# Cross-attention and a scan: keys, queries and values two batches ahead, and tile 0 reading the common probabilities

### Which function is being tuned?

```python
x  = _layernorm(builder_state, g1, beta1)          # 4 batches a core, T = 256, H = 256
base_n = _layernorm(base_state, g1, beta1)
x = residual + _mha(x, base_n, ...)                # 8 heads of 32, softmax over 256 keys
residual = x
U = (_layernorm(x, g2, beta2) @ W_in.T + b_in) @ Bmat
def step(s, u_t):
    s = silu(s @ A.T) + u_t                        # S = 64; one step for each of the 256 positions
    return (s, s)
x = residual + einsum('tbs,sh->bth', states, Cmat)
return x + (program_probs.mean(axis=1) @ W_prog.T + b_prog)[:, None, :]
```

### What was edited?

Keys and queries get a buffer for each batch instead of two in turn. TensorE's order is written out: the transposes and projections of a batch now come up to two batches ahead of its scores, so after the queries of batch 3 only `project_values(3)` and `setup(2)` are left of the projections. ScalarE's and VectorE's orders follow. The first queries of batch 3 lose their path: `values_first` reads `probs_exp` for all batches, two batches at a time, and runs for batches 2 and 3 behind the last exponentials. The inputs of batch 0 are both normalised on VectorE. The loads of `packed` and `prob_in` go behind those of all batches. One matmul more is in `raise_clock`, and the values of tile 2 begin one part later in the scan.

```diff
-        qT = [sb(f"qT{i}", [P, NG, T]) for i in range(2)]
-        kT = [sb(f"kT{i}", [P, NG, T]) for i in range(2)]
+        qT = [sb(f"qT{i}", [P, NG, T]) for i in range(B)]
+        kT = [sb(f"kT{i}", [P, NG, T]) for i in range(B)]
...
+        singles = [("context", 0), ("x", 0), ("keys", 0), ("queries", 0), ("values", 0), ("context", 1), ("keys", 1), ("x", 1),
+                   ("turned", 0), ("queries", 1),
+                   ("context", 2), ("values", 1), ("x", 2), ("turned", 1), ("keys", 2), ("setup", 0), ("queries", 2),
+                   ("context", 3), ("values", 2), ("turned", 2), ("x", 3), ("keys", 3), ("setup", 1), ("turned", 3),
+                   ("queries", 3),
+                   ("values", 3), ("turned", 4), ("setup", 2), ("first values", 0),
+                   ("turned", 5), ("turned", 6), ("turned", 7)]
+        in_second = singles.index(("turned", 5))
+
+        def bank_number(what, n):
+            i = singles.index((what, n))
+            return i % 2 if i < in_second else 1
 
         def bank_of(what, n):
-            return bank[singles.index((what, n)) % 2]
+            return bank[bank_number(what, n)]
+
+        def bank_before(what, n):
+
+            i = singles.index((what, n))
+            same = [one for one in singles[:i] if bank_number(*one) == bank_number(what, n)]
+            return same[-1] if same else None
...
-                if b == 1:
-                    sp.dma_start(packed[:], pack).then_inc(pack_in, 16)
-                    sp.dma_start(prob_in[:], probs.rearrange("b (p c) s -> p b (c s)", p=P)).then_inc(progs_in, 16)
+            sp.dma_start(packed[:], pack).then_inc(pack_in, 16)
+            sp.dma_start(prob_in[:], probs.rearrange("b (p c) s -> p b (c s)", p=P)).then_inc(progs_in, 16)
...
-                normalise(c_in, b, 2, c_rstd[b], c_normed[b])
                 if b:
+                    normalise(c_in, b, 2, c_rstd[b], c_normed[b])
...
             context(0)
             keys(0)
-            for s in range(B):
-                if s < B - 1:
-                    context(s + 1)
-                else:
-                    first_exponentials()
-                if s:
-                    exponentials(s - 1, 1)
-                if s < B - 1:
-                    states(s + 1)
-                keep_values(s)
-                if s < B - 1:
-                    keys(s + 1)
-                else:
-                    keep_first()
-                if s == 0:
-                    setup_input()
+            keep_values(0)
+            context(1)
+            keys(1)
+            states(1)
+            queries(1)
+            context(2)
+            keep_values(1)
+            exponentials(0, 0)
+            states(2)
+            keys(2)
+            setup_input()
+            queries(2)
+            context(3)
+            exponentials(0, 1)
+            keep_values(2)
+            states(3)
+            keys(3)
+            exponentials(1, 0)
+            queries(3)
+            exponentials(1, 1)
+            keep_values(3)
+            for s in range(2, B):
                 exponentials(s, 0)
-                if s < B - 1:
-                    queries(s + 1)
-            exponentials(B - 1, 1)
+                exponentials(s, 1)
...
+            def normalise(src, first, rstd, done):
+                dve.wait_ge(rstd, 1)
+                for c in range(NC):
+                    m = first + c
+                    last = dve.tensor_scalar(src[:, 0, c], src[:, 0, c], mv1[:, 0, m, 0:1], rstd1[:, 0, m:m + 1],
+                                             ALU.subtract, ALU.mult)
+                last.then_inc(done, 1)
+
             context_statistics(0)
             state_statistics(0)
-            dve.wait_ge(x_rstd[0], 1)
-            for c in range(NC):
-                last = dve.tensor_scalar(x_in[:, 0, c], x_in[:, 0, c], mv1[:, 0, c, 0:1], rstd1[:, 0, c:c + 1],
-                                         ALU.subtract, ALU.mult)
-            last.then_inc(x_normed[0], 1)
-            context_statistics(1)
+            normalise(c_in, 2, c_rstd[0], c_normed[0])
+            normalise(x_in, 0, x_rstd[0], x_normed[0])
             dve.wait_ge(vecs_in, 16)
             dve.wait_ge(xT_psum, 1)
             for k in range(NG):
                 last = dve.tensor_scalar(xnT[0][:, k], bank_of("x", 0)[:, k], g1[:, k:k + 1], beta1[:, k:k + 1],
                                          ALU.mult, ALU.add)
             last.then_inc(xT_done, 1)
+            context_statistics(1)
+            state_statistics(1)
             dve.wait_ge(q_psum, 1)
             for g in range(NG):
                 last = dve.tensor_scalar(qT[0][:, g], bank_of("queries", 0)[:, g], bq[:, g:g + 1], None, ALU.add)
             last.then_inc(q_done, 1)
-            state_statistics(1)
+            context_statistics(2)
...
-            def first_scores():
-
-                e = B - 1
-                pe.wait_ge(k_done, e + 1)
-                pe.wait_ge(q_done, e + 1)
-                dst = take_bank("first", e)
-                for g in range(NG):
-                    for j in range(NJ):
-                        prod = pe.matmul(dst[head_rows(j), g], qT[e % 2][head_rows(j), g, 0:TO], kT[e % 2][head_rows(j), g],
-                                         start=True, stop=True, tile_position=(HD * j, HD * j))
-                        if g == NG - 1:
-                            prod.then_inc(first_psum, 1)
-
-            def first_transposed():
-                pe.wait_ge(first_exp, 1)
-                dst = take_bank("firstT", B - 1)
-                for g in range(NG):
+            def values_first(first):
+
+                for h in range(NH):
                     for c in range(NC):
-                        last = pe.transpose(dst[:, g, P * c:P * c + P], first_rows[:, g, P * c:P * c + P], ident[:])
-                last.then_inc(firstT_psum, 1)
-
-            def values_first(b):
-
-                for h in range(NH):
-                    g, j = divmod(h, NJ)
-                    for c in range(NC):
-                        if b == B - 1:
-                            weights = first_probs[:, g, c, TO * j:TO * j + TO]
-                        else:
-                            weights = probs_exp[b][:, h, c, 0:TO]
-                        last = pe.matmul(values_v[TO * b:TO * b + TO, h], weights, v_aug[:, b, c, h],
-                                         start=(c == 0), stop=(c == NC - 1), tile_position=(0, TO * b))
+                        for b in (first, first + 1):
+                            last = pe.matmul(values_v[TO * b:TO * b + TO, h], probs_exp[b][:, h, c, 0:TO], v_aug[:, b, c, h],
+                                             start=(c == 0), stop=(c == NC - 1), tile_position=(0, TO * b))
                 last.then_inc(o_psum, 1)
...
-            raise_clock(12)
+            raise_clock(13)
             context_transposed(0)
             x_transposed(0)
             keys(0)
             queries(0)
-            for s in range(B):
-                if s == B - 1:
-                    first_scores()
-                scores(s, 0)
-                if s < B - 1:
-                    context_transposed(s + 1)
-                if s:
-                    logits(s - 1, 1)
-                if s < B - 1:
-                    x_transposed(s + 1)
-                project_values(s)
-                if s == B - 1:
-                    first_transposed()
-                maxima(s, 0)
-                if s == B - 1:
-
-                    pe.wait_ge(firstT_done, 1)
-                    values_first(0)
-                    values_first(1)
-                scores(s, 1)
-                if s < B - 1:
-                    keys(s + 1)
-                    setup(s)
-                else:
-                    pe.wait_ge(exp_done, 4 * s)
-                    values_first(s - 1)
-                    pe.wait_ge(v_done, B)
-                    values_first(s)
-                logits(s, 0)
-                maxima(s, 1)
-                if s < B - 1:
-                    queries(s + 1)
-            pe.wait_ge(turned_done, 2 * B)
+            project_values(0)
+            context_transposed(1)
+            scores(0, 0)
+            keys(1)
+            x_transposed(1)
+            maxima(0, 0)
+            queries(1)
+
+            scores(0, 1)
+            context_transposed(2)
+            project_values(1)
+            logits(0, 0)
+            x_transposed(2)
+            maxima(0, 1)
+            keys(2)
+            setup(0)
+            queries(2)
+
+            scores(1, 0)
+            context_transposed(3)
+            logits(0, 1)
+            project_values(2)
+            maxima(1, 0)
+            x_transposed(3)
+            scores(1, 1)
+            keys(3)
+            setup(1)
+            logits(1, 0)
+            maxima(1, 1)
+            queries(3)
+
+            scores(2, 0)
+            logits(1, 1)
+            project_values(3)
+            maxima(2, 0)
+            setup(2)
+            scores(2, 1)
```

(109 more changed lines are left out.)

### Where does the old version spend its time?

How to read it: one execution, slowest core, us unless ns; L and a number is a source line. 1 busy time by engine, 2 the same in 40 slices (tenths; PEclk the granted TensorE clock), 3 DMA queues, 4 the chain that set the end, 5 groups by cost and what they waited for, 6 DMA issues and landing times.

```text
span 227.7 us, 8202 instructions; the slowest of 8 cores (222.5 to 227.7 us)
## 1 busy us (share of the span) xinstructions
PE 201.8 (89%) x3744; PEld 128.0 (56%) x3744; DVE 67.5 (30%) x179; ACT 79.3 (35%) x317; POOL 38.7 (17%) x46
## 2 busy tenths in 40 slices
PE   7097598797795997899999999999999999999992
PEld 7075486575673785665666654654654655443231
DVE  0534460572354254112331222231311312310000
ACT  2011326625734508133333333333333333333330
POOL 2651905329200001102001020020020010200000
PEclk9758799999999999799999999999999999999998
DMA  5899100000000000000000000000000100000000
GB/s 123 280 295 208 23 3 0 1 3 0 4 0 0 3 3 3 0 3 6 3 26 3 17 14 3 27 3 3 26 3 4 29 3 3 26 0 9 21 0 23
DMA packets 5682, 6.85 MB, mean 30 GB/s; under 512 B 464, under 2 KB 5136, under 8 KB 5648
## 3 DMA queue, kind: packets, MB, share of 16 engines
q1 hardware_dynamic: 5232, 5.81, 9.5%
q10 hardware_dynamic: 416, 0.52, 0.9%
HBM read 5.28 MB, written 1.05 MB: 28 GB/s over the span
## 4 chain that ended last, share of the span: by engine, by line
PE 81%; DVE 5%; ACT 3%; issue 3%; POOL 3%; DMA 2%; DVEq 0%; ACTq 0%
PE unit L821 30%; PE unit L1016 10%; PE bank L770 6%; PE bank L645 4%; PE unit L696 4%; PE bank L834 3%; PE unit L858 3%; PE unit L677 3%; PE bank L655 3%; DMA c_in<-in_ctx 2%; ACT probs_exp L374 2%; PE bank L764 2%; PE unit L869 2%; PE bank L814 2%; DVE neg_max L461 2%
## 5 line engine op out<-in xcount | busy, mean ns | idle before, releaser
L821 PE MATMUL unit<-packed 128*32 128x192 f32 (+3 forms) x510 | 112.6, 315 | 0.0
L425 ACT ACTIVATE yu<-unit 64x4 f32<-64x4 f32 x255 | 43.6, 171 | 88.4 <-PE unit L1016 88.4
L1016 PEld LDWEIGHTS unit<-yu,packed 128*32 128x32 f32 x1020 | 37.0, 108 | 58.0 <-ACT yu L425 48.8
L1016 PE MATMUL unit<-yu,packed 128*32 128x4 f32 x1020 | 59.3, 183 | 0.6 <-DVE yu L574 0.6
L821 PEld LDWEIGHTS unit<-packed 128*32 128x32 f32 x510 | 43.0, 111 | 0.0
L770 PE MATMUL bank<-v_aug,probs_exp 128*32 128x33 f32 x896 | 33.2, 204 | 0.4 <-DVE o_sb L506 0.4
L319 POOL TENSOR_TENSOR rstd<-rstd,minus_half 128x1 f32<-128x1 f32 x8 | 4.4, 554 | 126.1 <-DVE rstd L564 126.1
L461 DVE TENSOR_REDUCE neg_max<-unit 128x4 f32<-128x1024 f32 x16 | 18.9, 1221 | 11.9 <-PE unit L677 11.8
L770 PEld LDWEIGHTS bank<-v_aug,probs_exp 128*32 128x32 f32 x896 | 21.3, 112 | 0.8 <-DVE o_sb L506 0.5
L374 ACT ACTIVATE probs_exp<-unit 128x1024 f32<-128x1024 f32 x16 | 15.5, 1021 | 15.1 <-PE unit L700 15.1
L696 PE MATMUL unit<-qT,kT 32*128 32x256 f32 x128 | 10.1, 399 | 3.1 <-DVE neg_max L461 3.1
(11 more groups left out here) (113 smaller groups left out, 207.1 us busy)
## 6 DMA issues: line engine op xcount, KB each, us to landing
c_in<-in_ctx SPq DMA_DIRECT2D x4, 256.0 KB, 10.4
resid<-in_x SPq DMA_DIRECT2D x4, 256.0 KB, 8.7
out<-out_sb SPq DMA_DIRECT2D x8, 128.0 KB
x_in<-in_x SPq DMA_DIRECT2D x3, 256.0 KB, 9.4
packed<-in_pack SPq DMA_DIRECT2D x1, 736.0 KB, 11.0
wkv<-in_wkvT SPq DMA_DIRECT2D x1, 512.0 KB, 8.3
x_in<-in_x ACTq DMA_DIRECT2D x1, 256.0 KB, 5.4
wq<-in_wqT ACTq DMA_DIRECT2D x1, 256.0 KB, 6.8
```

Of the source, the lines that this page charges most:

```text
L425: act.activation(yu[0:S, t // TO, :, t % TO], z_bank, ACT.Silu).then_inc(y_ready, 1)
L821: pe.matmul(clock_bank[:, 0:columns], aT2[:, 0:HD], woT[:, 0, 0:columns], start=True, stop=True, tile_position=(0, P - HD))
L1016: z = pe.matmul(z_bank[HD * i:HD * i + HD], aT2[:, HD * i:HD * i + HD], yu[:, (t - 1) // TO, :, (t - 1) % TO], start=True, stop=True, tile ...
```

### How long did it take before?

| | before |
|---|---|
| time, median of 3 | 230.17 us (229.81 to 230.27) |
| the profiled execution | 229.45 us, span of its slowest core 227.7 us |
| spans of the 8 cores | 222.5 to 227.7 us |
| busy: TensorE, ScalarE, VectorE, GpSimd | 89%, 35%, 30%, 17% of the span |
| granted TensorE clock, slices 1 to 6 of 40 (5.7 us each) | 9 7 5 8 7 9 tenths, then 9 nearly throughout |
| first step of the scan | at 93.24 us |
| chain that ended last | TensorE 81%, VectorE 5%, ScalarE 3%, issue 3%, GpSimd 3%, DMA 2% |

### Did it help?

Run time went up by 1.2%.

| | before | after |
|---|---|---|
| time, median of 3 | 230.17 us (229.81 to 230.27) | 232.81 us (232.21 to 233.81) |
| the profiled execution | 229.45 us, span 227.7 us | 233.81 us, span 231.7 us |
| first scores of batch 0, slowest core | 20.80 us | 19.93 us |
| first scores of batch 2 | 54.86 us | 60.55 us |
| first scores of batch 3 | 71.15 us | 72.89 us |

The kernel became slower: the ratio to before is 1.0123, 95% interval 1.0078 to 1.0169. All milestones are those of each run's slowest core, core 6 before and core 1 after. The ratios here leave out the executions in which one die ran disturbed, while a median of n is over all of them. The profile after is that of an execution at the upper end of its three, so its milestones lie further from before (4.4 us in all) than the medians do (2.6 us).

A forecast was written before the change was run, and what follows sets the result against it. TensorE was taken to bound the stage ahead of the scan only in part, the scan unchanged. 4.4 us earlier plus 5.5 shorter made 9.9, less 1.7 held back: 8.2 us faster, 222.0 us, range 218.8 to 225.5.

The forecast's parts named there:

- The front: Before batch 0's scores: VectorE normalising the first pair starts TensorE 2.2 us earlier; earlier statistics, shorter waits and less low clock give 2 us.
- The middle: Batches up to batch 2's scores: projections moved ahead fill eviction waits; with the front, these scores start near 50.5, not 54.86.
- The end: From batch 2's scores to the first projection: about 27 us instead of 32.51, with hardly any projection left in it.
- The walk: TensorE's order before the first projection, followed: about 27 us for four groups from batch 2's scores.
- the 1.7 that the forecast held back for handovers: Taken off the summed gain of 9.9 us for handovers between engines that the hand walk leaves out: 1.7 us.
- From projection to scan: From the first projection to the scan's first step: stays 5.9 us.
- The way to slower that the prediction named: Last four groups: scores and logits wait for units, clock falls; 10 us each gives about 234 us; slower overall: 0.05.

### Why was the prediction wrong?

**What made the kernel slower.** The forecast was 222.0 us, 8.2 faster than before; the kernel took 232.8 us, 2.6 slower. TensorE lost its clock in two places that the change opened: in the middle behind a new wait of 2.24 us, and in the last stage, where batches 2 and 3 are left with scores and logits that wait for VectorE and ScalarE, and the last exponentials, values, division and transpose stand in series. That took more than the new order gave. The test put back nothing that the change removed. The eviction of batch 2's states on ScalarE was put ahead of the exponentials of batch 0 (the swap), and twelve matmuls that only fill time were put into TensorE's waits of the last stage. This brought the changed kernel from 1.012 of before (232.8 us) to 0.976 of its own runs of before (224.2 us). The swap alone gave 228.4 us (0.995), with all eight cores at a clock of 1.00 from 30 to 50 us. On the slowest cores of the two kernels the scan then begins 10.1 us earlier (98.70 against 88.61 us), and the stretches show where these lie:

| stretch, slowest core, us | before | after | after, swap and filling matmuls |
|---|---|---|---|
| to the first scores of batch 0 | 20.80 | 19.93 | 19.27 |
| on to the first scores of batch 2 | 34.06 | 40.62 | 34.56 |
| on to the last scores of batch 3 | 25.45 | 17.46 | 17.46 |
| on to the first projection | 7.06 | 13.60 | 11.46 |
| on to the scan | 5.87 | 7.09 | 5.86 |

Of the 6.06 us in the second line, 1.26 are the shorter wait (2.24 less 0.98) and the other 4.8 the clock. Core 7 of the changed kernel confirms it: with the same wait of 2.24 us and a clock of 1.00 it took 35.8 us for this stretch. In the last two lines the filling matmuls shorten no wait for another engine, so 2.14 and 1.23 us are the clock alone. That makes 8.2 of the 10.1 us; 1.26 are the wait and 0.66 an earlier start. Without these 8.2 us the changed kernel would have begun its scan near 90.5 us, 2.7 ahead of before; with them it began 5.5 behind. This is an estimate from one execution of each.

The levels are read from durations: the queries in the dip took 3.78 us against 1.89 at full clock, a factor of two, which is 1.2 GHz against 2.4. The Trainium skill, TensorE: Matmul & The Clock Gate, section "HAM oscillation — how this bites in real kernels", tells of a kernel whose matmuls wait some 3 to 5 us for a DMA: the clock falls in the wait and the next matmuls run cold. The slowest core's trace agrees in kind, with a wait of 2.24 us that cost 4.8 us on top of itself; core 7, with the same wait and a clock of 1.00, shows that it need not.

**The front (forecast: 2.2 us earlier, and 2 more from shorter waits and a better clock): right in kind, too large.** The slowest core gained 0.87 us to the first scores, its first load having come 1.6 us later than in the profile before; the middle of the eight cores gained about 1.5 us (19.6 to 18.0 us). The better clock came too: from 20 to 30 us the slowest core had 0.83 in before and 1.00 in after. In before the stretch on to batch 2's scores took 34.06 us on the slowest core and 32.45 to 32.47 on the four cores whose clock was 1.00 from 18 to 32 us, so this was worth 1.6 us.

**The middle (forecast: moving the projections ahead fills the waits, so batch 2's scores start near 50.5 instead of 54.86): this is the step that failed.** They started at 60.55. The new order made a wait of 2.24 us, longer than the 0.70 to 0.98 us waits of a batch in before that it was to fill: the keys of batch 2 stood behind the eviction of the states, and this behind 1.94 us of exponentials. The forecast had walked TensorE's order and taken ScalarE's for granted. Behind that wait the clock fell. With the swap they started at 53.8, still 3.3 us behind the forecast. About 2 of these are a term that it left out: it counted 5 us for one more batch's keys, queries and transposes ahead of these scores, but the values of batch 2 lie there now as well, 1.99 us. Most of the rest is the front, which gave about 1 us less than forecast there: 1.5 us to the first scores and 1.6 us of clock, against 4.2.

**The end (forecast: 27 us from batch 2's scores to the projection instead of 32.51): right in direction.** After took 31.1 us, and 28.9 with the clock held. The walk was short by 1.9 us, against the 1.7 that the forecast held back for handovers; no run divides these. The clock took 2.1 more.

**From projection to scan (forecast: 5.9 us as before): wrong by 1.2 us.** It took 7.09 us, all of it the clock, and 5.87 in every core of the kernels that kept it.

**The way to slower that the prediction named** (scores and logits waiting for each other's units, the clock falling in the gaps, 10 us a group) is in part what happened. The groups kept their pace of 5.1 us (72.89 to 78.01), so its price was wrong, but the clock did fall. The prediction gave every way to slower together a chance of 0.05, and the sum took every duration at the full clock. That was the fault behind the largest part of the miss, 8.2 us.

**The missing own path.** The change removed the scores, exponentials and transposes that the first 32 queries of batch 3 had for themselves, ahead of the rest. With the order of before and only this path removed, the kernel took 234.4 us, 1.85% over before (1.1 to 2.6%). In the new order, with the swap, putting the path back took 228.4 us to 224.0. At full clock it is still worth 3.2 us: the best core of the kernel with the path took 214.6 us at a clock of 1.000, that of the kernel with filling matmuls instead 217.8 us at 0.999. From the last scores to the projection these cores took 6.5 and 11.5 us, of which 1.8 go back for the path's own scores and transposes. The times of the slowest cores (224.0 and 224.2 us) can't be told apart, since the kernel with the path and without filling matmuls still loses clock on some cores (0.83 from 65 to 75 us on its slowest). So the new order with the swap pays, and the removal of the path does not.

What stays open: the changed kernel as it was and the kernels of the tests were timed against different runs of before, so the 8.6 us between 232.8 and 224.2 go through their ratios to before, not a direct comparison. Why cores with the same wait differ in their clock was not tried, nor was a kernel with the swap, the own path and filling matmuls together.

### What carries over to other kernels?

When an order is rewritten for one engine, walk the engines that evict for it too: an eviction of 1 us behind 2 us of other work became the longest wait of the middle stage. In this kernel a sum in full-clock durations held only where TensorE stayed busy. Where a change thins out its work or puts it in series, price that stretch again at the low clock, and look at the slowest core, since one core that loses it sets the time. A path that seems double work may be there to keep a long operation off the path to the next stage; compare what it overlaps with what it costs.

### What did the runs show of the hardware?

One wait of the same length, 2.24 us, had three outcomes in one execution: from the keys behind it to the next scores two cores took 5.7 us, four 7.3 us, and two 9.6 and 9.8 us. The shorter wait of 0.98 us left all eight at a clock of 1.00. In the last stage of the changed kernel TensorE's longest wait on the slowest core was 2.01 us, and all eight cores lost the clock there for part of the time (0.63 to 0.86 on average from 75 to 100 us). Filling matmuls in those waits held a clock of 1.00 on the slowest core and delayed neither the scores of batch 3, which still came 5.1 us apart, nor the values behind the last exponentials, which started within 0.1 us of their end.
